# Maxima seven slots ahead of the exponentials, their transposition behind the sums of heads

## What was changed

`LEAD` is the number of slots by which the M units run ahead of the E tiles: `LEAD` slots of maxima are computed before slot 0, and slot s then holds the E tiles of slot s and the M units of slot s + `LEAD`. `MAX_AT` is the place of a group's transposition, in slots from the start of the group before: it moves from half of that group's third slot (its index 2) to 0.7 of its second (index 1). "pv" stands at 0.55 of each slot, the transposition of the heads' sums at 0.5 of the second slot of every other group.

```diff
@@ -48,7 +48,7 @@
 PHASES = ((0, 0), (0, 1), (0, 2), (1, 0), (0, 3), (1, 1), (1, 2), (1, 3))
 PHASE_SLOTS = GROUPS * BLOCKS
 SLOTS = len(PHASES) * PHASE_SLOTS
-LEAD = 6
+LEAD = 7
@@ -167,7 +167,7 @@
-PV_AT, MAX_AT, HEADS_AT, TAKE_HEADS_AT = 0.55, 2.5, 1.5, 0.5
+PV_AT, MAX_AT, HEADS_AT, TAKE_HEADS_AT = 0.55, 1.7, 1.5, 0.5
```

## The program it belongs to

```python
x = x + attn0(layernorm(x))      # latent projections, causal softmax
x = x + ffn0(layernorm(x))       # int4 weight and a low-rank term
x = x + attn1(layernorm(x))      # circulant projections, full softmax
x = x + ffn1(layernorm(x))       # relu squared, then 5 spiking steps

# attention, for each batch and head
s = q @ k.T / sqrt(8)            # layer 0: masked above the diagonal
p = softmax(s)                   # exp(s - max(s)) / sum(exp(s - max(s)))
y = p @ v
```

## Where the time went without the edit

| | before |
|---|---|
| median of 3 runs, us | 467.2 (466.43 to 467.29) |
| profiled execution, its own time, us | 470.79 |
| span of that execution, us | 469.0 |
| mean granted clock of TensorE | 0.937 |
| PE busy | 404.6 us, 86% |
| DVE busy | 362.3 us, 77% |
| ACT busy | 293.0 us, 62% |
| POOL busy | 152.4 us, 33% |
| chain that ended last | PE 50%, DVE 30%, ACT 10%, issue 5%, POOL 4%, DMA 2% |

### Profiler output for the unedited kernel

One profiled execution on the slowest core, in us unless ns is written; L12 is line 12 of the kernel. 1 busy time (PEld: TensorE's weight loads), 2 busy tenths in 40 slices (PEclk: granted clock), 3 DMA queues, 4 the chain that ended last, 5 costly groups with the idle time before them and its releaser, 6 DMA issues.

```text
span 469.0 us, 9143 instructions
## 1 busy us (share of the span) xinstructions
PE 404.6 (86%) x3394; PEld 165.1 (35%) x3395; DVE 362.3 (77%) x799; ACT 293.0 (62%) x621; POOL 152.4 (33%) x189
## 2 busy tenths in 40 slices
PE   4758989998988899999888997889999879998993
PEld 2423544554534331234443341222322312223361
DVE  5376896787698989966887669788996798967266
ACT  2413667675856577797565775458779566796630
POOL 7602233323535252013224416422230230205225
PEclk9865999998999899999997998689999999999996
DMA  3664311330141022103110211200311000000000
GB/s 94 104 121 107 88 48 47 93 82 2 24 115 36 3 63 74 36 1 80 36 36 2 51 31 34 58 1 2 80 35 36 1 3 22 2 1 2 22 1 23
DMA packets 25280, 19.91 MB, mean 42 GB/s; under 512 B 4418, under 2 KB 24532, under 8 KB 25236
## 3 DMA queue, kind: packets, MB, share of 16 engines
q1 hardware_dynamic: 24276, 16.97, 15.4%
q0 software_dynamic: 960, 2.36, 1.9%
HBM read 3.59 MB, written 1.05 MB: 10 GB/s over the span
## 4 chain that ended last, share of the span: by engine, by line
PE 50%; DVE 30%; ACT 10%; issue 5%; POOL 4%; DMA 2%; POOLq 0%; SPq 0%; DVEq 0%; ACTq 0%
DVE row_max L1101 19%; PE heads_bank L1007 15%; PE bank_dve L945 9%; ACT probs L1366 6%; PE bank_act L919 5%; PE bank_act L810 3%; PE bank_act L840 2%; PE bank_dve L779 2%; PE bank_act L774 2%; PE bank_dve L960 2%; PE bank_act L832 2%; PE bank_dve L990 2%; PE bank_act L960 1%; PE bank_act L983 1%; DVE membrane L1211 1%
## 5 line engine op out<-in xcount | busy, mean ns | idle before, releaser
L1101 DVE TENSOR_REDUCE row_max<-bank_dve 128x1 f32<-128x512 f32 (+2 forms) x448 | 268.0, 646 | 60.1 <-PE bank_dve L960 29.3
L1366 ACT ACTIVATE probs<-bank_act 128x512 f32<-128x512 f32 (+1 forms) x448 | 224.8, 575 | 91.9 <-PE bank_act L960 45.0
L945 PE MATMUL bank_dve<-k_stack,q_stack 62*128 62x512 bf16 (+3 forms) x512 | 152.2, 361 | 29.5 <-DVE row_max L1101 22.8
L919 PE MATMUL bank_act<-q_stack,k_stack 64*128 64x512 bf16 (+3 forms) x512 | 131.6, 353 | 3.2 <-DMA q_stack<-max_rows 1.3
L1007 PE MATMUL heads_bank<-probs,v_ones 128*18 128x512 f32 (+3 forms) x1024 | 120.7, 542 | 0.5 <-ACT probs L1366 0.2
L945 PEld LDWEIGHTS bank_dve<-k_stack,q_stack 62*128 62x128 bf16 x512 | 39.7, 95 | 168.1 <-DVE row_max L1101 141.3
L960 PE MATMUL bank_dve<-mask_qk,pick 64*128 64x64 bf16 (+1 forms) x384 | 43.4, 207 | 0.0
L919 PEld LDWEIGHTS bank_act<-q_stack,k_stack 64*128 64x128 bf16 x512 | 34.8, 95 | 21.9 <-ACT probs L1366 10.5
L960 PE MATMUL bank_act<-mask_kq,pick 64*128 64x64 bf16 (+1 forms) x384 | 41.5, 204 | 0.0
L960 PEld LDWEIGHTS bank_dve<-mask_qk,pick 64*128 64x128 bf16 x384 | 32.0, 100 | 5.9 <-issue 1.5
L960 PEld LDWEIGHTS bank_act<-mask_kq,pick 64*128 64x128 bf16 x384 | 29.9, 98 | 8.0 <-issue 1.4
(11 more groups left out here) (230 smaller groups left out, 457.9 us busy)
## 6 DMA issues: line engine op xcount, KB each, us to landing
k_stack<-parts_k SPq DMA_DIRECT2D x36, 128.0 KB, 2.9
q_stack<-parts_q SPq DMA_DIRECT2D x36, 128.0 KB, 2.4
x_normed<-in_L_attn_x_dram SPq DMA_DIRECT2D x4, 256.0 KB, 4.3
x_added<-in_L_attn_x_dram SPq DMA_DIRECT2D x4, 256.0 KB, 3.3
q_stack<-max_rows SPq DMA_DIRECT2D x64, 4.0 KB
k_stack<-minus_ones SPq DMA_DIRECT2D x6, 128.0 KB, 3.4
q_stack<-parts_q SPq DMA_DIRECT2D x12, 64.0 KB, 3.4
k_stack<-parts_k POOLq DMA_DIRECT2D x12, 64.0 KB, 2.9
```

The lines of the kernel that those rows point to most:

```text
L919: return pe.matmul(bank_of(("E", slot, t))[:, k * width:(k + 1) * width], k_stack[n][lo:lo + ROWS, pair, kb * P:(kb + 1) * P], q_stack[n][ ...
L945: return pe.matmul(bank_of(("M", slot, u))[:, k * width:(k + 1) * width], q_stack[n][lo:lo + MAX_ROW, pair, qb * P:(qb + 1) * P], k_stack[ ...
L1101: dve.tensor_reduce(to, scores, AX_X, ALU.max).then_inc(dve_read, 1)
L1366: act.activation(probs[slot % P_RING][:, begin:begin + len(js) * width], act_bank(use)[:, 0:len(js) * width], ACT.Exp).then_inc(act_read, 1)
```

## On the chip

Run time went down by 0.5%.

Measured in the same rounds, the changed kernel took 464.97 us (median of 8, 463.35 to 466.53) and the kernel before 466.81 us (8, 465.73 to 469.22): ratio 0.995, 95% interval 0.9927 to 0.9974. Measured once more in later rounds it took 466.92 us (12, 464.33 to 467.45) against 467.05 us: ratio 0.9987, interval 0.9966 to 1.0008. So the gain is small, 0.1% to 0.5%, and only the first measurement has it clear of its interval.

What follows compares the result with a forecast made beforehand. TensorE was taken to set the pace of the attention slots, VectorE close behind. 467.2 - 3.0 - 1.3 - 1.5 + 1.3 + 2.0 = 464.7 us, range 461.2 to 468.8.

Steps and rivals of the forecast that it cites:

- The wait for the split: At the transposition of a group's maxima: placed behind the sums of heads, TensorE's 3.5 us of waits lose about 3.0 us.
- The wait for the load: At the load of the maxima: with over two slots in place of one and a half, its 1.3 us of waits go.
- Better balance in layer 0: In layer 0 the longest slots now carry the most maxima; 1.5 us off TensorE's 22.8 us of waits, an estimate.
- The longer start: Before the first exponential: one more slot of maxima, paced by VectorE, adds 1.3 us, hardly given back at the end.
- VectorE takes savings back: Where VectorE binds, an earlier TensorE only waits at the next bank; 2.0 us of savings taken back, an estimate.
- The stack needed a slot earlier: Each phase's stack transfers: waits there or a low-clock start, with savings lost, give 470.0 us; slower by over 0.2%: 0.21.

## Afterwards

### Why the prediction was right, and which of its terms were not

The changed kernel was forecast at 464.7 us and took 464.97 us in the first rounds and 466.92 us in later ones, against 466.81 and 467.05 us of the kernel before. Direction and size are right for the first and the size is too large for the second. That the sum met the first so closely is partly luck: three of its five terms were off, in ways told below.

**The main cause.** The seventh slot of lead lets the transposition of a group's maxima leave its place directly in front of the sums of heads without either end of the hand-over coming late; the gain of 0.1% to 0.5% comes from that, and no run shows another source. A group's maxima have to pass through the split on VectorE, the transposition, a copy on ScalarE and two small transfers, 3.0 us at the least from transposition to first use, before TensorE may start the next group's exponentials. With six slots of lead none of the three places tried suits both ends. At half of the third slot TensorE waited 3.5 us for the split and 1.3 us for the load. Moved to 0.7 of that slot it waited 13.2 us for the load, and the kernel took 475.6 us; moved to 0.2, 25.4 us for the split, and 485.0 us. With seven slots of lead the maxima are ready a slot sooner. That alone took 470.0 us, with the load still late (4.1 us); with the transposition then moved to 0.2 of the third slot it took 465.4 us, and at 0.7 of the second, the change, 465.0 and 466.9 us, both without a matmul waiting for split or load. So it needs both halves of the change.

Taking the waits away is not enough, though. With seven slots of lead and the transposition at half of the second slot, directly in front of the sums, no matmul waited for split or load either, and the kernel took 469.3 and 468.1 us, 0.3% and 0.2% more than the kernel before. In the rounds of the first, the place at 0.2 of the third slot took 3.9 us less, and in those of the second the change took 1.2 us less. The kernel before had its transposition directly in front of the sums, too. How the gain divides between the waits and this place is open, and so is the way by which the place costs time.

**The wait for the split, 3.0 us off.** The wait went: 3.5 us before, none after. The reason given was that the sums of heads hide the split. With six slots of lead they do: the transposition moved behind them had no such wait. In the changed kernel they aren't needed for it, since with seven slots of lead and the transposition still in front of the sums, in the third or the second slot, this wait was gone as well. The lead hides it there. Being behind the sums rather than directly in front of them is worth something apart from that wait, 1.2 us by the medians of the same rounds.

**The wait for the load, 1.3 us off.** The wait went. But the term counted only the 1.3 us that matmuls waited and not how near to this edge the order stood: with six slots of lead, moving the transposition from 0.5 to 0.7 of the slot brought 11.9 us more of it and, with 3.5 us fewer for the split, cost 8.3 us. What such a wait is worth with seven slots is less clear: 4.1 us of it went between two places that are both directly in front of the sums, and the time fell by only 1.4 to 2.0 us.

**Better balance in layer 0, 1.5 us off.** Wrong. It was said that the longest slots would now carry the most maxima. The longest, with 2048 columns of exponentials, still has 1024 of maxima; exponentials and maxima together were 3072, 2560, 2560 and 2048 columns in the four slots of a group, and are now 3072, 3072, 2560 and 1536, which is less even. With the old pairing put back into the changed kernel, everything else and the number of columns at the start being the same, the time was 463.7 us against 465.0 and 466.9 us, and the waits for VectorE at the score products were 20.9 us against 25.6 and 23.4 us. So the new pairing gains nothing and probably costs 1 to 4 us, by the medians or by the ratios to the kernel before (0.991 against 0.995 and 0.999); the three come from three sets of rounds. The new pairing put into the kernel before took 472.9 us, but there the last slot of a group's maxima also holds 1536 columns, and the hand-over comes late.

**The longer start, 1.3 us on.** At most partly right. The first exponentials' score products begin no later: at 40.2 and 39.5 us in the two traces of the changed kernel, 40.3 us before. In each of these, 3.4 us pass between the first transposition and that product, and TensorE has the products of the seventh slot of maxima behind it by then, within the hand-over. The first sums of heads begin at 45.1 and 44.4 us in place of 44.0 us, but by then the order beside the exponentials differs, too. What the start costs isn't shown, beyond at most 1.1 us at this point.

**VectorE takes savings back, 2.0 us on.** Right in kind, too small by the waits: TensorE's waits for row maxima grew from 22.8 + 2.6 to 25.6 + 5.4 us in the profiled executions, by 5.6 us (by 3.5 us in the later profile). The second part is the wait before the transposition of the heads, 5.4 us in place of 2.6; it was 6.3 us with the lead alone, so it comes with the lead. This and the balance were mis-sized with errors in the same direction, so the terms as measured do not add up to the measured gain: the waits of matmuls that went (3.5 + 1.3 us) are fewer than those that came (5.6 us), and the time fell all the same. What the prediction did not have, the cost of the place directly in front of the sums, goes the other way. The weight loads' own waits for the load of the maxima went too (2.5 us before, none after), and they overlap with matmuls in a way that the rows do not price. How the last two or three microseconds divide stays open.

**The stack needed a slot earlier**, the feared way to 470 us, did not happen. The wait of 1.9 us that it was built on comes once, at the start of the kernel before any exponential, and was 1.5 and 2.2 us in the two traces of the changed kernel. The timeline of the first has it there:

```profile
25.85 0.40 PE L945 MATMUL bank_dve<-k_stack,q_stack 62*128 62x128 bf16 x4 [1.55 <-DMA q_stack<-parts_q]
```

No other wait for a stack's transfers is in TensorE's list.

### What to carry to other kernels

Where a result must go round through other engines and a transfer before its consumer, look at both ends: how long TensorE waits at the point where it enters (here for the split) and at the point where it is used (here for the load). If moving the point one way only trades one wait for the other, more lead is what is missing, and lead without moving the point gains nothing either; try them together. A wait of 1.3 us in such a list can be the visible edge of a 13 us one: the distance in time to the consumer says more than the wait. And try several points where no wait is left, since they are not equal: here three such places took 465 to 469 us. When slots of unequal work are shifted against each other, add up the columns of each pair before counting on a better balance.

### What was not expected of the hardware

The granted clock of an execution differs between kernels that do the same work, and the time goes with it. Within each kernel the executions with a clock of 0.01 more were about 2 us shorter (a line fitted to all executions of all kernels with one slope). The kernel before had median clocks of 0.950 to 0.951 in the three sets of rounds, the changed one 0.9455 and 0.941. If the clock is what makes the time, part of what the order gains is given back there, 1 to 2 us by that slope, an estimate. Why the changed order gets less clock no run here shows; the kernel with the longest waits (485.0 us) had a low one, too, 0.9425.

A transposition that takes 0.2 us, swapped with the sums of heads and in some groups with a side step, moved the median by 1.2 us in the same rounds, though no wait of a matmul in the trace stands for it.
